# Layer 1's sum pass: one-hot matrices made by ScalarE, every fourth weighing done by VectorE

### What is the reference?

```python
score = jnp.einsum('ehd,ehd->eh', q[dst], k[src]) * rel_pri / sqrt_dk
m = jax.ops.segment_max(score, dst, num_segments=n)
ex = jnp.exp(score - m[dst])
z = jax.ops.segment_sum(ex, dst, num_segments=n)
attn = ex / z[dst]
agg = jax.ops.segment_sum(v[src] * attn[:, :, None], dst, num_segments=n)
```

### Which lines change?

ScalarE makes the one-hot matrices: per four steps four operations `abs(rel - node)` of 128x125 and one `relu(1 - that)` of 128x500, into a buffer of eight matrices in place of sixteen. VectorE makes none any more; it weighs the rows of steps 3, 7, 11 and 15 of each 16, from four to seven steps ahead of its adds, and for that loads four edge-tile numbers into registers too. GpSimd weighs the other twelve. `blocks_of_steps` and the last pass through VectorE's loop are written out accordingly.

```diff
+VECTOR_WEIGHS = (3, 7, 11, 15)
+
+
 def edge_sum(nc, G, T, v_d, acc, weights):
+
 
 
 
 
     hold = G["hold"]
     per = UNROLL // LOAD
-    sems = dict(hot=0, weighted=0, summed=SUM_SLOTS, added=SUM_SLOTS, cleared=0, **{f"in{k}": 0 for k in range(LOADED)})
+    sems = dict(apart=0, hot=0, weighted=0, weighted_v=0, summed=SUM_SLOTS, added=SUM_SLOTS, cleared=0,
+                **{f"in{k}": 0 for k in range(LOADED)})
     with phase(nc, "sum1", sems) as (block, s, sb, ps):
         rows = sb("rows", [EP, LOADED, LOAD, VW])
-        hot = sb("hot", [EP, UNROLL, TP])
+        apart, hot = sb("apart", [EP, 2, 4, TP]), sb("hot", [EP, 8, TP])
         wr = sb("wr", [EP, SUM_SLOTS, VW])
         sums = ps("sums", SUM_SLOTS)
+
+        def heads(t):
+            return t.rearrange("p (h e) -> p h e", h=H1)
+
+        def weigh(eng, u, e):
+            w = tile_of(weights, e)
+            return eng.tensor_tensor(heads(wr[:, u % SUM_SLOTS, :]), heads(rows[:, u // LOAD, u % LOAD, :]),
+                                     w.unsqueeze(2).to_broadcast([EP, H1, HEAD + 1]), ALU.mult)
 
         @block.sync
         def _(sp):
             def loads(j):
                 for k in range(per):
                     if not isinstance(j, int):
-                        hold(sp, s["weighted"], UNROLL * (j - 1) + (k + 1) * LOAD)
+                        hold(sp, s["weighted"], (UNROLL - len(VECTOR_WEIGHS)) * (j - 1) + (k + 1) * (LOAD - 1))
+                        hold(sp, s["weighted_v"], len(VECTOR_WEIGHS) * (j - 1) + k + 1)
                     sp.dma_start(rows[:, k].rearrange("p s d -> p (s d)"),
                                  v_d[bass.ds(per * j + k, 1)].rearrange("a p n -> (a p) n")).then_inc(s[f"in{k}"], 16)
             blocks_of_steps(sp, loads)
@@ -1228,21 +1242,33 @@
         @block.gpsimd
         def _(pool):
             regs = [pool.alloc_register(f"sum_e{i}") for i in range(4)]
-
-            def heads(t):
-                return t.rearrange("p (h e) -> p h e", h=H1)
-
             with pool.Fori(0, STEPS // UNROLL) as j:
                 for u in range(UNROLL):
-                    step, slot = UNROLL * j + u, u % SUM_SLOTS
+                    step = UNROLL * j + u
                     if u % 4 == 0:
                         e = load_four(nc, pool, regs, T["e"], step, ETILES - 1)
                         hold(pool, s[f"in{u // LOAD}"], 16 * j + 16)
+                    if u in VECTOR_WEIGHS:
+                        continue
                     hold(pool, s["summed"], step + 1)
-                    w = tile_of(weights, e[u % 4])
-                    pool.tensor_tensor(heads(wr[:, slot, :]), heads(rows[:, u // LOAD, u % LOAD, :]),
-                                       w.unsqueeze(2).to_broadcast([EP, H1, HEAD + 1]), ALU.mult
-                                       ).then_inc(s["weighted"], 1)
+                    weigh(pool, u, e[u % 4]).then_inc(s["weighted"], 1)
+
+        @block.scalar
+        def _(act):
+            def matrices(step, u, j):
+                b = u // 4 % 2
+                for k in range(4):
+                    last = act.activation(apart[:, b, k, :], T["nodes"][:], ACT.Abs, bias=T["rel"][:, bass.ds(step + k, 1)],
+                                          scale=-1.0)
+                last.then_inc(s["apart"], 1)
+                act.wait_ge(s["apart"], 4 * j + u // 4 + 1)
+                act.wait_ge(s["summed"], step + 4)
+                act.activation(hot[:, 4 * b:4 * b + 4, :], apart[:, b], ACT.Relu, bias=G["ones"][:, 0:1], scale=-1.0
+                               ).then_inc(s["hot"], 1)
+
+            with act.Fori(0, STEPS // UNROLL) as j:
+                for u in range(0, UNROLL, 4):
+                    matrices(UNROLL * j + u, u, j)
 
         @block.tensor
         def _(pe):
@@ -1251,14 +1277,18 @@
                     step, slot = UNROLL * j + u, u % SUM_SLOTS
                     if u % 4 == 0:
                         pe.wait_ge(s["hot"], 4 * j + u // 4 + 1)
-                    pe.wait_ge(s["weighted"], step + 1)
+                    done = len([k for k in VECTOR_WEIGHS if k <= u])
+                    if u in VECTOR_WEIGHS:
+                        pe.wait_ge(s["weighted_v"], len(VECTOR_WEIGHS) * j + done)
+                    else:
+                        pe.wait_ge(s["weighted"], (UNROLL - len(VECTOR_WEIGHS)) * j + u + 1 - done)
                     pe.wait_ge(s["added"], step + 1)
-                    pe.matmul(sums[0:TP, slot, 0:VW], hot[:, u, :], wr[:, slot, :], start=True, stop=True
+                    pe.matmul(sums[0:TP, slot, 0:VW], hot[:, u % 8, :], wr[:, slot, :], start=True, stop=True
                               ).then_inc(s["summed"], 1)
 
         @block.vector
         def _(v):
-            n_regs = [v.alloc_register(f"sum_n{i}") for i in range(4)]
+            e_regs, n_regs = ([v.alloc_register(f"sum_v{k}{i}") for i in range(4)] for k in ("e", "n"))
             v.memset(acc[:], 0.0).then_inc(s["cleared"], 1)
             v.wait_ge(s["cleared"], 1)
 
@@ -1268,16 +1298,26 @@
                 v.wait_ge(s["added"], step + SUM_SLOTS)
                 v.tensor_tensor(a, a, sums[0:TP, u % SUM_SLOTS, 0:VW], ALU.add).then_inc(s["added"], 1)
 
-            for k in range(0, HOT_AHEAD, 4):
-                one_hot_of_four(v, T, hot, k, k).then_inc(s["hot"], 1)
-            with v.Fori(0, STEPS // UNROLL) as j:
+            def weigh_ahead(step, u, j, e):
+                v.wait_ge(s[f"in{u // LOAD}"], 16 * j + 16)
+                v.wait_ge(s["summed"], step + 1)
+                weigh(v, u, e).then_inc(s["weighted_v"], 1)
+
+            e = load_four(nc, v, e_regs, T["e"], 0, ETILES - 1)
+            weigh_ahead(3, 3, 0, e[3])
+
+            def steps(j, last=False):
                 for u in range(UNROLL):
                     step = UNROLL * j + u
                     if u % 4 == 0:
-                        v.wait_ge(s["summed"], step + HOT_AHEAD - 12 + SUM_SLOTS)
-                        one_hot_of_four(v, T, hot, step + HOT_AHEAD, u + HOT_AHEAD).then_inc(s["hot"], 1)
                         n = load_four(nc, v, n_regs, T["n"], step, NT - 1)
+                        if not (last and u == UNROLL - 4):
+                            e = load_four(nc, v, e_regs, T["e"], step + 4, ETILES - 1)
+                            weigh_ahead(step + 7, (u + 7) % UNROLL, j + (u + 7) // UNROLL, e[3])
                     add(step, u, n[u % 4])
+            with v.Fori(0, STEPS // UNROLL - 1) as j:
+                steps(j)
+            steps(STEPS // UNROLL - 1, True)
 
 
 def fold(nc, G, name, jobs):
```

### What does the profiler show before the change?

One profiled execution on the slowest core, in us unless ns is written; L12 is line 12 of the kernel. 1 busy time (PEld: TensorE's weight loads), 2 busy tenths in 40 slices (PEclk: granted clock), 3 DMA queues, 4 the chain that ended last, 5 costly groups with the idle time before them and its releaser, 6 DMA issues. The chain is left out here.

```text
span 7076.1 us, 116678 instructions
## 1 busy us (share of the span) xinstructions
PE 5435.8 (77%) x22570; PEld 4028.4 (57%) x22571; DVE 3882.4 (55%) x11957; ACT 2032.0 (29%) x4762; POOL 3876.2 (55%) x3584
## 2 busy tenths in 40 slices
PE   0367899699987999799768989777777437777898
PEld 0256777577766777588655658544444223334556
DVE  3464555455554555444353324677777477777563
ACT  0143444444453444433212321222222110000221
POOL 0345777277755777277630000477777418888542
PEclk9898999899998999899887779888788659999898
DMA  4344666366644665266530001699999715553001
GB/s 142 73 98 87 112 114 111 69 114 112 117 91 86 113 114 110 62 110 110 89 119 19 0 5 63 201 312 312 313 311 309 200 48 166 165 165 105 7 0 41
DMA packets 500043, 866.14 MB, mean 122 GB/s; under 512 B 71357, under 2 KB 346196, under 8 KB 499016
## 3 DMA queue, kind: packets, MB, share of 16 engines
q0 software_dynamic: 222912, 450.13, 30.7%
q1 hardware_dynamic: 277032, 414.86, 18.5%
HBM read 579.51 MB, written 285.27 MB: 122 GB/s over the span
## 5 line engine op out<-in xcount | busy, mean ns | idle before, releaser
L2004 POOL DMA_INDIRECT scores_rows<-kv_d,scores_idx x848 | 833.9, 983 | 1013.1 <-ACT scores_idx L1201 755.9
L1450 POOL DMA_INDIRECT edge_sums<-both_e_comb,both_e_sidx x600 | 956.9, 1595 | 306.5 <-issue 160.1
L2054 PE MATMUL scores_qe_ps<-Q,scores_hotT 125*128 x1696 | 719.6, 515 | 280.3 <-DVE scores_prod L2067 241.3
L1436 POOL DMA_INDIRECT both_e_rows<-xn_d,both_e_didx x600 | 602.3, 1004 | 524.8 <-DVE both_e_didx L1399 289.3
L1243 POOL TENSOR_TENSOR sum_wr<-sum_rows,MK_SC 128x264 f32<-128x264 f32 x848 | 601.8, 720 | 306.1 <-DMA sum_rows<-v_steps_d 213.4
L1256 PE MATMUL sum_sums_ps<-sum_wr,sum_hot 128*125 128x264 f32 x1696 | 551.4, 423 | 159.0 <-POOL sum_wr L1243 97.5
L2054 PEld LDWEIGHTS scores_qe_ps<-Q,scores_hotT 125*128 125x128 f32 x1696 | 323.1, 237 | 488.5 <-issue 471.5
L816 PE MATMUL both_hid_ps<-both_hbT,m_W 128*128 128x250 f32 x2400 | 569.7, 380 | 6.7 <-ACT both_hbT L724 6.6
L838 PE MATMUL both_ff_ps<-m_W,both_gelu 128*125 128x256 f32 x2400 | 567.3, 379 | 0.4
L1478 PE MATMUL both_e_bank_ps<-both_e_rows,both_e_same 128*128 128x257 f32 x1200 | 382.4, 400 | 176.4 <-ACT both_e_comb L1489 174.4
L1256 PEld LDWEIGHTS sum_sums_ps<-sum_wr,sum_hot 128*125 128x125 f32 x1696 | 251.7, 186 | 458.5 <-POOL sum_wr L1243 361.8
(11 more groups left out here) (624 smaller groups left out, 10782.4 us busy)
## 6 DMA issues: line engine op xcount, KB each, us to landing
v_steps_d<-scores_rows SPq DMA_DIRECT2D x212, 528.0 KB
sum_rows<-v_steps_d SPq DMA_DIRECT2D x212, 528.0 KB, 3.5
both_e_srow<-src_tiles SPq DMA_DIRECT2D x75, 512.0 KB, 3.8
both_qin<-q_d SPq DMA_DIRECT2D x75, 250.0 KB
q_d<-both_q SPq DMA_DIRECT2D x75, 250.0 KB
scores_rows<-kv_d,scores_idx POOLq DMA_INDIRECT x848
edge_sums<-e_zero POOLq DMA_DIRECT2D x8, 1606.2 KB, 26.1
kv_d<-proj_kv SPq DMA_DIRECT2D x25, 507.8 KB
```

What stands on the lines that cost most here:

```text
L1436: pool.indirect_dma_start(self.rows[:, u, 0:D], None, self.G["xn_d"], bass.IndirectOffsetOnAxis(ap=self.didx[:, b, u:u + 1], axis=0)).then ...
L1450: pool.indirect_dma_start(self.acc[u % REPLICAS], bass.IndirectOffsetOnAxis(ap=self.sidx[:, b, u:u + 1], axis=0), self.comb[:, u % self.sl ...
L2004: pool.indirect_dma_start(rows[:, u, :], None, kv_d, bass.IndirectOffsetOnAxis(ap=idx[:, u // 4, u % 4:u % 4 + 1], axis=0)).then_inc(ring[ ...
L2054: pe.matmul(qe[:, u % 4, 0:D], hotT[:, u % 2, :], tile_of(Q, n[u % 4]), start=True, stop=True).then_inc(s["q_ps"], 1)
```

### How long did it take before?

| what | value |
|---|---|
| time, median of 3 runs | 7091.61 us (7086.9 to 7094.9) |
| profiled execution | 7077.8 us, span 7076.1 us |
| granted TensorE clock, mean | 0.904 |
| PE busy | 5435.8 us (77%) |
| VectorE (DVE) busy | 3882.4 us (55%) |
| ScalarE (ACT) busy | 2032.0 us (29%) |
| GpSimd (POOL) busy | 3876.2 us (55%) |

### What did the forecast say?

The prediction took VectorE's chain to bound the sum pass: about 3.28 us per turn of four against 3.24, 212 x 0.04 = 9 us slower, so 7,100 us, range 7,035 to 7,150.

### Did it help?

Run time went up by 1.6%.

The change makes the kernel slower: 7198.09 us (median, 7195.52 to 7207.92) against 7090.0 us for the kernel before, a ratio of 1.0159 (95% interval 1.0145 to 1.0174). The profiled execution spans 7195.9 us against 7076.1, the granted TensorE clock is 0.901 against 0.904.

The account below looks back on a forecast made before the run.

Parts of the forecast that it names:

- VectorE's chain sets the end: Sum pass: VectorE's adds and longer stretch set the end, about 3.28 us per turn; GpSimd, losing about 150 us, stops limiting.
- ScalarE keeps up: Sum pass, ScalarE: its five small operations per four steps take at most 2.9 us, so it should keep up.
- the shorter operation's gain is eaten by exposed loads: VectorE's turn of four steps: the shorter weighing's gain is nearly eaten by exposed register loads, ending 9 us slower over 212 turns.
- the weighing starts 0.95 to 1.05 us after the last add: VectorE's longer stretch: two register loads, register arithmetic and waits delay the weighing's start to 0.95 to 1.05 us after the add.
- register arithmetic and waits: VectorE, ahead of the weighing: "some" such work besides two loads, within 0.95 to 1.05 us; no size of its own given.
- a little more: VectorE, at each turn of the loop: slightly more than the 1.25 to 1.4 us between adds; no size given.
- The next add 0.3 us behind it: VectorE's longer stretch: the next add starts 0.3 us behind the weighing's start; the weighing takes about 0.35 us.
- Collisions with GpSimd: VectorE's weighing: colliding with GpSimd as the one-hot does would cost up to 0.3 us per turn, some 60 us.
- the long stretch: VectorE, between the two adds around the weighing: 1.25 to 1.4 us, instead of 1.32 with the one-hot.
- The case made for a faster kernel: VectorE: loads overlap the running add, weighing starts at 0.7 us, turn 2.95 us, about 7,030 us; faster had chance 0.32.

### Why was the prediction wrong?

The forecast was 7,100 us, in a range of 7,035 to 7,150; 7198.09 us were measured. The main cause of the slowdown is the second register load on VectorE, with the register work that goes with it. The weighing needs the number of its edge tile, so VectorE loads four such numbers into registers every four steps, behind a like load of node-tile numbers. The two loads and the register work between and behind them run one after the other in VectorE's instruction stream, ahead of the weighing, and VectorE is idle meanwhile: 222.8 us in the pass, against 8.6 us ahead of the one-hot matrices before. Without the second load (the weights then came from a fixed tile) the kernel took 7067.41 us, 0.9988 of the kernel before; with both loads moved one turn ahead, behind adds whose successors wait anyway, it took 7071.15 us, 0.9989. The change as it stands is 1.0159. Where VectorE did that second load and no weighing at all, the kernel took 7137.3 us, 1.0089, against 0.9893 without the load.

- That VectorE's chain sets the end, and GpSimd stops doing so, was right. A turn of four is three adds 0.64 us apart and one longer stretch, before and after, and GpSimd's wait for TensorE rose from 88 to 424 us.
- That ScalarE keeps up was right. With its one-hot matrices alone, and all weighing left to GpSimd, the kernel took 7006.73 us, 0.9893 of before.
- That the shorter operation's gain is eaten by exposed loads was the right mechanism with the wrong size. The failed step is the term "the weighing starts 0.95 to 1.05 us after the last add". It measured 1.34 us in an ordinary turn and 1.90 us where the loop turns; the mean is the idle time of 1.05 us plus the add's 0.43, 1.48 us. The two loads were priced rightly, at 0.35 us each. What was too small in it is the "register arithmetic and waits" around them: they were left 0.25 to 0.35 us a turn, and they measured 0.65 us in an ordinary turn (1.34 us less two loads of 0.345) and 1.21 us where the loop turns. The loads start 0.6 us apart, since up to 0.21 us of register work stands between them, and leaving one out took 0.62 us of idle time out of a turn, not 0.35.
- The loop's own turn was put down as "a little more". It puts the weighing off by 1.90 - 1.34 = 0.56 us, 52 times, 29 us. Before, VectorE was idle ahead of the one-hot for only 8.2 us in 50 turns of the loop, 0.16 us each.
- "The next add 0.3 us behind it" was 0.42 us in the mean: (810.4 / 212) - 3 x 0.64 - 1.48. The weighing behind it was put at 0.35 us, and the shortest took 432 ns. Collisions with GpSimd lengthened it to 524 ns in the mean: 92 ns x 212 = 20 us.
- Together the long stretch measured 1.48 + 0.42 = 1.90 us in the mean where 1.25 to 1.4 were forecast, so the turn was 3.82 us instead of 3.28, and the pass longer by 119 us instead of 9.
- The case made for a faster kernel, in which the loads overlap the running add, holds for the first load of an ordinary turn only: it starts within 0.1 us of the add and runs under it. The second starts after the add has ended, and where the loop turns, so does the first (at 6205.6 us, when the add of 6205.07 us had ended).

The change can be taken apart in steps. ScalarE's one-hot matrices alone bring the kernel to 0.9893 of before; a quarter of the weighing on VectorE, without its load, brings that to 0.9988, so the weighing itself uses up nearly all of the gain; the load brings it to 1.0159. The load thus costs 1.7% of the time with the weighing and 2.0% without it (0.9893 to 1.0089), more than the weighing's 1.0%. Turning the order around, so that the node load ran behind the weighing, brought only 0.3% (7164.72 us), since 0.43 us of weighing hide little of 0.34 us of load and its register work.

The collision is real too, but it was not the cause. GpSimd's weighings took 720 ns in the mean before, and 628 ns, none over 632, with VectorE's operations on two SBUF inputs gone. In the change, the 156 of VectorE's 212 weighings that overlap one of GpSimd's in the trace took 556 ns in the mean, the other 56 took 433. With the loads moved ahead, VectorE's weighings collided more (750 ns in the mean against 524), and yet the kernel was 1.7% faster than the change. The Trainium skill, page "SBUF — State Buffer", section "Who interferes with whom", says that a VectorE instruction with two SBUF inputs contends with a GpSimd instruction that reads SBUF, and one with at most one SBUF input, outside the two-port modes, does not. The traces agree on both: the weighings and the one-hot, with two SBUF inputs, grew as said, and the adds, which take their second input from PSUM, were 414 to 432 ns in every run beside a busy GpSimd.

### What carries over to other kernels?

Price an operation that is moved to another engine with all that the new engine's sequencer must do for it: register loads, copies of registers, addresses and waits, here 0.62 us a turn around a load of 0.34 us, more than the operation itself (0.52 us). Where the engine's chain of waits sets the pace, look for what the removed operation was hiding, since a load under a 1.05 us operation costs nothing and the same load under 0.43 us does. And take a change of two halves apart: here one half gained 1.1% and the other lost 2.7%.

### What did the runs show of the hardware that was not expected?

- Two register loads in a row on VectorE's sequencer start 0.6 us apart, at 0.34 us each; up to 0.21 us of register work lies between. The Trainium skill, page "Perfetto Trace Analysis", section "Sequencer Loop", says that a sequencer pushes an engine instruction into a queue, and starts executing a control instruction itself. It doesn't name register loads. The traces fit if these are of the second kind: a load that follows a 1.05 us one-hot ran under it, and the weighing that follows two loads started at 6210.57 us, 0.3 us after the second was done.
- A load issued right behind an add of 0.43 us, whose successor waits for its semaphore, put the successor off by 0.12 to 0.14 us (0.76 to 0.78 us apart instead of 0.64), though VectorE itself is idle for 0.21 us between such adds.
- A turn of the loop put the first operation of VectorE behind two loads off by 0.56 us. Before, where the one-hot came ahead of the load, the turn left VectorE idle for 0.16 us.
